# Attention scores as side-by-side products of 64 and 34 rows, and the maxima's bfloat16 parts made before they are turned

**Profiler page.** How to read it: one execution, slowest core, us unless ns; L and a number is a source line. 1 busy time by engine, 2 the same in 40 slices (tenths; PEclk the granted TensorE clock), 3 DMA queues, 4 the chain that set the end, 5 groups by cost and what they waited for, 6 DMA issues and landing times. The chain is left out here.

```text
span 2372.3 us, 31646 instructions; the slowest of 8 cores (2315.8 to 2372.3 us)
## 1 busy us (share of the span) xinstructions
PE 2044.9 (86%) x11010; PEld 1227.8 (52%) x11010; DVE 1560.5 (66%) x3292; ACT 1017.2 (43%) x1550; POOL 805.9 (34%) x892
## 2 busy tenths in 40 slices
PE   6999948999999999999564999999938999537968
PEld 5898821222222222222553898989837777412246
DVE  5887637888899999995473454444427776435633
ACT  3444514666676777777341222222222221115720
POOL 3457864223221111100153233333326542056310
PEclk8888856888899999999786999999959999758979
DMA  4014542112211211200633001010040000243110
GB/s 120 10 60 119 171 136 79 52 47 54 75 54 33 59 51 36 59 15 1 177 137 120 21 21 41 21 41 21 14 129 24 27 19 10 65 125 101 51 47 9
DMA packets 116722, 145.47 MB, mean 61 GB/s; under 512 B 22516, under 2 KB 91380, under 8 KB 115926
## 3 DMA queue, kind: packets, MB, share of 16 engines
q1 hardware_dynamic: 92982, 106.66, 14.9%
q0 software_dynamic: 23584, 36.80, 5.4%
HBM read 94.02 MB, written 49.03 MB: 60 GB/s over the span
## 5 line engine op out<-in xcount | busy, mean ns | idle before, releaser
L1211 DVE TENSOR_REDUCE f_fa_pm<-f_fa_ring 128x1 f32<-128x512 f32 x1152 | 732.9, 684 | 100.5 <-PE f_fa_ring L1290 90.9
L1181 ACT ACTIVATE f_fa_probs<-f_fa_score 128x1024 f32<-128x1024 f32 (+1 forms) x640 | 565.9, 936 | 352.4 <-PE f_fa_score L1310 351.8
L1310 PE MATMUL f_fa_score<-f_fa_qs,f_fa_ks 98*128 98x512 bf16 (+1 forms) x1152 | 326.1, 402 | 27.7 <-DMA f_fa_qs<-f_fa_neg 14.6
L1323 PE MATMUL f_fa_acc<-f_fa_probs,f_fa_va 128*32 128x512 f32 (+1 forms) x2560 | 331.7, 592 | 1.0 <-ACT f_fa_probs L1181 1.0
L1290 PE MATMUL f_fa_ring<-f_fa_ks,f_fa_qs 64*128 64x512 bf16 x1152 | 278.1, 416 | 56.9 <-DMA f_fa_qs<-ffn_qk 55.2
L1290 PEld LDWEIGHTS f_fa_ring<-f_fa_ks,f_fa_qs 64*128 64x128 bf16 x1152 | 65.7, 93 | 407.8 <-DVE f_fa_pm L1211 287.8
L1124 POOL COPY f_fa_va<-f_fa_values 128x256 f32<-128x256 f32 x40 | 15.8, 395 | 534.2 <-PE f_fa_acc L1323 509.3
L1310 PEld LDWEIGHTS f_fa_score<-f_fa_qs,f_fa_ks 98*128 98x128 bf16 (+1 forms) x1152 | 92.1, 100 | 185.2 <-issue 108.0
L1863 POOL TENSOR_TENSOR fe_hl<-fe_v,fe_hh 128x384 fp32r<-128x384 f32 x88 | 88.8, 1015 | 103.2 <-ACT fe_hh L1902 103.0
L1944 DVE SCALAR_TENSOR_TENSOR fe_acc<-fe_ex,fe_row,fe_acc 128x256 f32<-128x256 f32 x132 | 63.9, 484 | 86.7 <-PE fe_ex L2019 83.3
L2709 POOL TENSOR_TENSOR ra_prod<-ra_q 128x1024 f32<-128x1024 f32 x32 | 73.0, 2280 | 98.0 <-ACT ra_q L2750 97.5
(11 more groups left out here) (448 smaller groups left out, 4499.1 us busy)
## 6 DMA issues: line engine op xcount, KB each, us to landing
ffn_qk<-fr_parts SPq DMA_DIRECT2D x96, 128.0 KB, 2.4
f_fa_ks<-ffn_qk SPq DMA_DIRECT2D x80, 128.0 KB
f_fa_raw<-w POOLq DMA_DIRECT2D x20, 512.0 KB, 5.4
fe_row<-sorted_rows SPq DMA_DIRECT2D x11, 780.0 KB, 4.5
f_fa_qs<-ffn_qk SPq DMA_DIRECT2D x128, 64.0 KB
f_fa_ks<-ffn_qk POOLq DMA_DIRECT2D x160, 32.0 KB, 3.0
f_fa_values<-ffn_values SPq DMA_DIRECT2D x5, 1024.0 KB, 12.4
fr_x<-x SPq DMA_DIRECT2D x8, 512.0 KB, 9.3
```

Source lines behind the costliest of these rows:

```text
L1181: nc.scalar.activation(probs[(2 * k + h) % 4][:, :], score[h][:, :], ACT.Exp, scale=SCALE).then_inc(exp_done, 1)
L1211: nc.vector.tensor_reduce(pm[:, j % 2, j // 4, j // 2 % 2:j // 2 % 2 + 1], bank(x)[:, :], AX.X, ALU.max).then_inc(ring_read, 1)
L1310: mm = nc.tensor.matmul(score[h][:, q:q + G], ks[u % NB][rows, h, k * P:(k + 1) * P], qs[u % NB][rows, h, q:q + G], start=True, stop=True)
L1323: mm = nc.tensor.matmul(acc[32 * s:32 * s + 32, :], va[u % NB][:, k, h, :], probs[(2 * k + h) % 4][:, q * HQ:(q + 1) * HQ], start=k == 0, ...
```

**Timings so far.**

| | us |
|---|---|
| median of 3 runs | 2333.47 (2333.45 to 2339.52) |
| span of the profiled execution, slowest core | 2372.3 |
| spans of cores 0 to 3 in it, granted clock | 2357.3 to 2372.3, 0.875 to 0.885 |
| spans of cores 4 to 7 in it, granted clock | 2315.8 to 2325.1, 0.915 to 0.916 |
| PE busy | 2044.9 (86%) |
| DVE busy | 1560.5 (66%) |
| ACT busy | 1017.2 (43%) |
| POOL busy | 805.9 (34%) |

**Reference program.**

```python
q = _apply_rope(q, sin, cos)          # (B, 16 heads, T, 16)
k = _apply_rope(k, sin, cos)
attn = jnp.einsum('bhqd,bhkd->bhqk', q, k) / np.sqrt(DH).astype(np.float32)
attn = jax.nn.softmax(attn, axis=-1)
sa = jnp.einsum('bhqk,bhkd->bhqd', attn, v)
```

**Change tried.**

- The rows are laid out anew: plane 0 holds the 64 main rows (head 0 at partitions 0 to 63, head 1 at 64 to 127), plane 1 the 32 remaining rows and the two of the maximum (0 to 33, 64 to 97). The zero rows are gone.
- The second pass does, for each 512 queries, four products: 64 rows of head 0, 64 rows of head 1, then 34 rows of each, accumulated in the same two banks. A score tile now holds both heads for 512 queries; ScalarE's exponential reads 128x1024 in both attentions (in the second it read 128x512 twice).
- The maximum is negated in VectorE's own reduction. GpSimd (for unit 0 VectorE) makes its two bfloat16 parts before the transposition, TensorE turns both with a bfloat16 identity, ScalarE copies them out, and VectorE's two operations on the turned maxima are gone.

```diff
-    MAIN, REST, ROWS, MAXIMA = (0, 64), (64, 32), ((0, 98), (0, 128)), (96, 0)
+    ROWS, MAXIMA = (0, 64), 2 * DH
+
+    NQ = query_tokens // G
...
-        probs = [sb(f"probs{i}", [P, query_tokens]) for i in range(4)]
+        probs = [sb(f"probs{i}", [P, 2, G]) for i in range(4)]
...
-        neg = sb("neg", [2 * QT, 2, P], BF16)
+        pair = sb("pair", [P, 2, 2, QT], BF16)
+        neg, identb = sb("neg", [4 * QT, P], BF16), sb("identb", [P, P], BF16)
...
-        score = [ps(f"score{i}", [P, query_tokens]) for i in range(2)]
+        score = [ps(f"score{i}", [P, 2, G]) for i in range(2)]
...
+        def tiles(u, k):
+
+            return range((u * KT + k) * NQ, (u * KT + k + 1) * NQ)
...
-            return [(qs[i][0:32, 1].bitcast(F32), 0.0), (ks[i][0:32, 1].bitcast(F32), 0.0), (ks[i][0:2, 1], 1.0), (ks[i][96:98, 0], 1.0)]
+            return [(ks[i][row + MAXIMA:row + MAXIMA + 2, 1], 1.0) for row in ROWS]
+
+        def split_maxima(eng, op, u):
+
+            eng.wait_ge(mx_ready, u + 1)
+            if u:
+
+                eng.wait_ge(ring_made, place["maxima", u - 1] + 1)
+            of_heads = mx[:, :].rearrange("p (h q) -> p h q", h=2)
+            op.tensor_copy(pair[:, :, 0], of_heads).then_inc(parts_ready, 1)
+            eng.wait_ge(parts_ready, 2 * u + 1)
+            op.tensor_tensor(pair[:, :, 1], of_heads, pair[:, :, 0], ALU.subtract).then_inc(parts_ready, 1)
...
                     for n in pieces_of(u, k):
                         split_piece(n)
+                    if k == KT - LEAD - 1 and u + 1 < units:
+                        split_maxima(pool, nc.gpsimd, u + 1)
...
             def exps(u, k):
-                for h in range(2):
-                    n = u * KT + k
-
-                    act.wait_ge(score_made, 2 * n + h + 1)
-                    if n >= 2:
-                        act.wait_ge(pv_done, n - 1)
-                    nc.scalar.activation(probs[(2 * k + h) % 4][:, :], score[h][:, :], ACT.Exp,
+                for n in tiles(u, k):
+
+                    act.wait_ge(score_made, n + 1)
+                    if n >= 4:
+                        act.wait_ge(pv_done, (n - 4) // NQ + 1)
+                    nc.scalar.activation(probs[n % 4][:, :, :], score[n % 2][:, :, :], ACT.Exp,
                                          scale=SCALE).then_inc(exp_done, 1)
+
+            def negatives(u):
+                x = ("maxima", u)
+                act.wait_ge(ring_made, place[x] + 1)
+                if u:
+
+                    act.wait_ge(rows_in[(u - 1) % NB], ((u - 1) // NB + 1) * 64)
+                nc.scalar.copy(neg[:, :], bank(x)[0:4 * QT, 0:P // 2].bitcast(BF16)).then_inc(neg_ready, 1)
...
+                    if k == KT - LEAD and u + 1 < units:
+                        negatives(u + 1)
...
                 nc.vector.tensor_reduce(mx[:, :].rearrange("p (h q) -> p h q", h=2), pm[:, :, :, :], AX.X,
-                                        ALU.max).then_inc(mx_ready, 1)
+                                        ALU.max, negate=True).then_inc(mx_ready, 1)
...
-            def negatives(u):
...
-                nc.vector.tensor_scalar(neg[:, 0], bank(x)[0:2 * QT, 0:P], -1.0, None, ALU.mult).then_inc(neg_ready, 1)
-                dve.wait_ge(neg_ready, u + 1)
-                nc.vector.scalar_tensor_tensor(out=neg[:, 1], in0=bank(x)[0:2 * QT, 0:P], scalar=-1.0,
-                                               in1=neg[:, 0], op0=ALU.mult, op1=ALU.subtract).then_inc(ring_read, 1)
...
             def turn_maxima(u):
                 x = ("maxima", u)
-                pe.wait_ge(mx_ready, u + 1)
+                pe.wait_ge(parts_ready, 2 * (u + 1))
+                if u == 0:
+                    pe.wait_ge(identb_ready, 1)
                 free(x)
-                nc.tensor.transpose(bank(x)[0:2 * QT, 0:P], mx[:, :], ident[:, :]).then_inc(ring_made, 1)
-
-            def second_pass(u, k, h):
-                n = u * KT + k
-                rows = slice(*ROWS[h])
-                if k == 0 and h == 0:
+                nc.tensor.transpose(bank(x)[0:4 * QT, 0:P // 2].bitcast(BF16), pair[:, :, :, :].rearrange("p h s q -> p (h s q)"),
+                                    identb[:, :]).then_inc(ring_made, 1)
+
+            def second_pass(u, k, n):
+
+                queries = slice(n % NQ * G, (n % NQ + 1) * G)
+                if k == 0 and n % NQ == 0:
 
                     pe.wait_ge(rest_in[u % NB], (u // NB + 1) * 6 * 16)
                     pe.wait_ge(rows_in[u % NB], (u // NB + 1) * 64)
-                if n:
-
-                    pe.wait_ge(exp_done, 2 * (n - 1) + h + 1)
-                for q in range(0, query_tokens, G):
-                    mm = nc.tensor.matmul(score[h][:, q:q + G], ks[u % NB][rows, h, k * P:(k + 1) * P],
-                                          qs[u % NB][rows, h, q:q + G], start=True, stop=True)
+                if n >= 2:
+
+                    pe.wait_ge(exp_done, n - 1)
+                for part, count in enumerate((4 * DH, 2 * DH + 2)):
+                    for h in range(2):
+                        rows = slice(ROWS[h], ROWS[h] + count)
+                        mm = nc.tensor.matmul(score[n % 2][:, h], ks[u % NB][rows, part, k * P:(k + 1) * P],
+                                              qs[u % NB][rows, part, queries], start=part == 0, stop=part == 1)
                 mm.then_inc(score_made, 1)
...
-                    mm = nc.tensor.matmul(acc[32 * s:32 * s + 32, :], va[u % NB][:, k, h, :],
-                                          probs[(2 * k + h) % 4][:, q * HQ:(q + 1) * HQ],
+                    n, at = tiles(u, k)[q * HQ // G], q * HQ % G
+                    mm = nc.tensor.matmul(acc[32 * s:32 * s + 32, :], va[u % NB][:, k, h, :], probs[n % 4][:, h, at:at + HQ],
                                           start=k == 0, stop=k == KT - 1)
```

More of the change, by code:

```diff
@@ L997, in ffn_attend @@
         ring_made, ring_read = sem("ring_made"), sem("ring_read")
-        mx_ready, neg_ready = sem("mx_ready"), sem("neg_ready")
+        mx_ready, parts_ready, neg_ready, identb_ready = sem("mx_ready"), sem("parts_ready"), sem("neg_ready"), sem("identb_ready")
         score_made, exp_done, pv_done = sem("score_made"), sem("exp_done"), sem("pv_done")
@@ L1035, in ffn_attend, with wait_read @@
         place = {x: n for n, x in enumerate(order)}
+        nth = {x: n for n, x in enumerate(x for x in order if x[0] != "maxima")}
         def bank(x):
             return ring[place[x] % 3]
+        def wait_read(eng, x):
+            if x[0] == "maxima":
+                eng.wait_ge(neg_ready, x[1] + 1)
+            else:
+                eng.wait_ge(ring_read, nth[x] + 1)
+        def tiles(u, k):
+            return range((u * KT + k) * NQ, (u * KT + k + 1) * NQ)
         @block.sync
@@ L1046, in load @@
                 if u >= NB:
-                    sp.wait_ge(score_made, (u - NB + 1) * 2 * KT)
+                    sp.wait_ge(score_made, (u - NB + 1) * KT * NQ)
                 q, k, at = qs[u % NB], ks[u % NB], u % NB
@@ L1050, in load @@
                     of_q, of_k = qk_d[0, 2 * u + h, :, :, 0:query_tokens], qk_d[1, 2 * u + h]
-                    sp.dma_start(k[MAIN[h]:MAIN[h] + 64, h], of_k[0:2].rearrange("(o b) d t -> o (b d) t", o=1).broadcast_to([2, 2 * DH, T])
+                    sp.dma_start(k[ROWS[h]:ROWS[h] + 64, 0], of_k[0:2].rearrange("(o b) d t -> o (b d) t", o=1).broadcast_to([2, 2 * DH, T])
                                  ).then_inc(loaded[at], 16)
                     for part in range(2):
-                        sp.dma_start(q[MAIN[h] + 32 * part:MAIN[h] + 32 * part + 32, h],
+                        sp.dma_start(q[ROWS[h] + 32 * part:ROWS[h] + 32 * part + 32, 0],
                                      of_q[part:part + 1].broadcast_to([2, DH, query_tokens])).then_inc(loaded[at], 16)
@@ L1063, in max_rows @@
             def max_rows(u):
[L1064 to L1068, removed]
-                    for h in range(2):
-                        at = MAXIMA[h] + part
-                        sp.dma_start(qs[u % NB][at:at + 1, h], neg[h * QT:(h + 1) * QT, part]).then_inc(rows_in[u % NB], 16)
+                sp.wait_ge(neg_ready, u + 1)
+                for h in range(2):
+                    for part in range(2):
+                        at = ROWS[h] + MAXIMA + part
+                        n = (2 * h + part) * QT
+                        sp.dma_start(qs[u % NB][at:at + 1, 1], neg[n:n + QT]).then_inc(rows_in[u % NB], 16)
             def store(b):
-                sp.wait_ge(ring_read, place["result", 8 * b + 7] + 1)
+                wait_read(sp, ("result", 8 * b + 7))
                 sp.dma_start(heads_d[b * T:b * T + query_tokens].rearrange("(k p) c -> p k c", p=P),
@@ L1132, in load_rest @@
                 if u >= NB:
-                    pool.wait_ge(score_made, (u - NB + 1) * 2 * KT)
+                    pool.wait_ge(score_made, (u - NB + 1) * KT * NQ)
                 q, k, at = qs[u % NB], ks[u % NB], u % NB
@@ L1136, in load_rest @@
```

(75 more changed lines are left out.)

**Forecast.** TensorE sets the first attention's step before, VectorE after the change. Savings of 22 us (0.7 us in 32 units) and 4 us in the second attention gave 2308 us, range 2286 to 2340.

**Outcome.** The edit saved 0.89% of the run time.

The changed kernel took 0.9911 of the time before, 95% interval 0.9889 to 0.9932: 0.9% faster. The profiled execution took 2313.44 us, with core spans of 2297.0 to 2311.7 us and granted clocks of 0.908 to 0.915; cores 4 to 7 of the profile before (2315.8 to 2325.1 us, 0.915 to 0.916) had nearly the same clock and are the ones compared with it. In some executions of any of these kernels the cores of one die or both show a lower granted clock and take some per cent longer, and the ratios here leave those executions out.

The account below looks back on a forecast made before the run.

Parts of the forecast that it names:

- its two sources: First attention: two shape changes fewer, TensorE's step 2.61 to about 2.4 us; two maxima operations off VectorE, 0.55 us a unit.
- A change of shape costs 0.1 us: TensorE, first attention: each of a step's four blocks holds about 0.1 us its columns don't need; two changes go.
- the feared slower case: Second pass: eight weight loads don't hide behind its pairs; 1.28 us, step some 0.1 us longer, 2363 us; slower 0.18.
- Then VectorE binds: First attention: with TensorE's step at about 2.4 us, VectorE's four reductions, 2.55 us, set the step.
- Taking the two operations off VectorE shortens the unit: First attention: VectorE's 21.7 us a unit less 0.55 is 21.2; with some 0.5 of waits the unit takes 21.7.
- The size: First attention: a unit falls from 22.4 to 21.7 us, saving 0.7 us in 32 units, 22 us.
- The second attention gains 4 us: Second attention: an estimated 0.5 us saved in each of its eight shorter units, 4 us.

**Why the prediction of 2308 us was close, and where it went wrong inside.**

The forecast was 1.1% faster; measured were 0.9%. The sum was nearly right, in part by luck: one of its two sources gave nothing, the other gave more than it was credited with, and one stage moved the wrong way.

**The main cause.** The second pass as side-by-side pairs of 64-row tiles takes away two of the four changes of tile shape in a step of TensorE, and the step of the first attention fell from 2.61 to 2.49 us. This is the whole gain: with the new layout alone, and the maxima still handled by VectorE, the kernel took 0.9897 (0.9854 to 0.9941) of the time before, and the first attention 725 us, as with the whole change, against 748 before. With the maxima's new path alone the kernel took 0.9982 (0.9956 to 1.0009), no gain that can be told from none.

**A change of shape costs 0.1 us (right).** The prediction read it out of the excess of each block over its columns. In the changed kernel the blocks that now meet their own shape lost it (a pair 0.32 to 0.23 us, the second pass 0.97 to 0.87), and the boundaries of the first-pass pairs with the value products kept it. Cutting the 34-row products to 32 rows, which made them tiles of a third shape, put 0.41 us onto the second pass for four changes and took the kernel to 2390.23 us. The Trainium skill ("TensorEngine Tiling (Array Packing)", section "Key Properties") says that changing the tiling mode drains TensorE, not a change of tile alone. The traces agree as far as they go: at a granted clock of 1.00 a change costs 0.10 us and a block next to its own shape none, but a hidden weight load of 0.09 to 0.10 us comes into the open at the same places, and how much of the price is draining stays open.

**The pairs' weight loads might not hide (the feared slower case; it didn't come, and its price was too low).** Eight loads a step hide behind the pairs: a second pass of four pairs takes 0.87 us up to the next block, where the four products took 0.97. Had it taken the feared 1.28 us, one change less would have left the step 0.31 - 0.10 = 0.21 us longer and not 0.1: the kernel with 32-row products had just this second pass of 1.28 us, a step of 2.82 instead of 2.61 us, and took 2390.23 us and not 2363.

**Then VectorE binds (nearly, and not by its busy time).** The prediction sized VectorE's four reductions at 2.55 us from busy time, but the step fell below that, to 2.49 us. Where nothing holds them the reductions start 0.60 us apart, 2.40 us for four. TensorE's blocks alone would be 0.23 + 0.87 + 0.32 + 1.00 = 2.42 us. The step is longer than either, because with three banks each engine waits once for the other: a reduction 0.08 us for its product, and the second member of a pair 0.07 us for that reduction. Two operations of 0.51 us added to VectorE in such a step lengthened the mean unit by 0.45 us and the first attention by 13 to 16 us, so VectorE has some 0.1 us to spare there and no more.

**Taking the two operations off VectorE shortens the unit (wrong).** The prediction took a unit to be VectorE's busy time plus some waits, 21.2 + 0.5, and credited the 0.55 us fully. But work of VectorE costs its time only in steps in which it has next to no pause. The two operations stood behind the transposition of the maxima, where TensorE had just spent about 1.2 us on value products and the transposition, and VectorE ran out of banks to read. Without them VectorE waits instead (9.6 us of idle time ahead of its reductions in 28 units, where the layout alone shows 1.3): a unit took 21.63 us with them and without them, while VectorE's busy share fell from 98.07 to 96.41%. The same 0.51 us of other work put into this place lengthened the mean unit by only 0.08 us.

**The size came out right for another reason.** The saving in a unit, 22.42 - 21.63 = 0.79 us, against 0.7 forecast, comes, with steps counted from second pair to second pair, from 0.12 to 0.13 us in each of four plain steps and in the one with the turned result (0.63 in all) and 0.19 us at the maxima, less 0.02 in the step behind; the step after the turned result gained nothing, since TensorE waits there for VectorE's division. The stage gave 23 us where 22 were forecast.

**The second attention gains 4 us (wrong: it lost 2 to 3).** On cores 4 to 7 the stage took 136.5 us on average before and 139.8 after; the two kernels with added VectorE work in the first attention, whose second attention is that of the change, took 138.8 and 139.0 (135.5 to 141.5). Its steps did shorten, from 1.43 to 1.33 us. But with 512 queries a unit lasts some 13 us, and the rows of the maximum must travel by DMA within three steps. Unit starts of core 7 after the change:

```profile
2149.15 0.22 PE L1327 MATMUL f_fa_ring<-f_fa_identb,f_fa_pair 128*16 128x128 bf16 x1
...
2149.99 2.42 SPq L1085 DMA_DIRECT2D f_fa_qs<-f_fa_neg  x4
...
2152.58 0.39 PE L1318 MATMUL f_fa_ring<-f_fa_ks,f_fa_qs 64*128 64x512 bf16 x2
2153.53 0.61 PE L1343 MATMUL f_fa_score<-f_fa_qs,f_fa_ks 64*128 64x512 bf16 x4 [0.56 <-issue]
```

The pair starts at 2152.58 and the score products 0.95 us later, where 0.23 is their usual distance: 0.7 us of waiting for the rows, whose four transfers were issued until 2152.41. In the kernel before that wait was 0.5 us. Two more steps of such a unit grew by 0.11 us each: the one with the maxima (1.89 to 2.00), where the second member of the pair starts 0.60 us after the first, held by VectorE, and the one behind the wait (1.43 to 1.54), where the value products' weights wait for ScalarE's exponential. So a quiet unit takes 12.76 us, before 12.81. Moving the maxima one step further ahead took the waits for the rows away, and the stage fell to 135.1 to 136.4 us. The loss beyond the even score lies in the first units, where queries and keys are still being loaded. On core 7 the wait ahead of the second unit is 7.6 us where it was 5.1, and a later one of 2.8 us is followed by products at the lower level of the clock (1.04 us for a second pass that takes 0.60). How much of the loss is the maxima's new path, how much the layout and how much chance in the order of the transfers stays open: with the layout alone the stage took 136.8 to 138.3 us, with the maxima's path alone 136.2 to 140.4.

**What to carry to other kernels.**

Where two engines are both 97% busy, the busy share doesn't say which one's work is worth removing: find the stretches in which an engine has no pause, for only there does its work cost its full time, and work that stands in a pause is free until the pause is closed. A line without gaps is not proof of that: where recorded times overlap, compare the starts with the shortest distance that the trace shows between two such operations. Count the changes of tile shape on TensorE as work of their own, and keep neighbouring blocks at one shape even if that means more instructions or more rows. Before crediting a gain per step to a short stage, check that what the next unit waits for (here a DMA of a few rows) shortens as well.

**What the runs showed of the hardware.**

- A change of tile shape between 64-row and 128-row, or 64-row and 32-row, products costs 0.10 us at a granted clock of 1.00; cutting 34 rows to 32 therefore made the kernel some 3% slower (2390.23 against 2313.44 us in single runs).
- Products of 34 rows beside 64-row ones run without that price. Their weights are loaded behind running products on the same rows: four pairs, eight loads, 0.87 us for 4 x 512 columns.
- VectorE's reductions of 128x512 from PSUM are recorded at 0.684 us each but start 0.60 us apart when nothing holds them.
- A bfloat16 transposition (128x32 weights) behind the value products had its weights loaded 0.43 us ahead and started 0.89 us after the first of them; the float32 one (128x16 weights) loaded its weights only when it began and started after 0.99 us.
